# ReLU of layer two on ScalarE, attention dot products on TensorE, layer two of groups 1 to 3 in three f16 passes

**Profile.** How to read it: one execution, slowest core, us unless ns; L and a number is a source line. 1 busy time by engine, 2 the same in 40 slices (tenths; PEclk the granted TensorE clock), 3 DMA queues, 4 the chain that set the end, 5 groups by cost and what they waited for, 6 DMA issues and landing times.

```text
span 134.5 us, 1767 instructions; the slowest of 8 cores (133.2 to 134.5 us)
## 1 busy us (share of the span) xinstructions
PE 127.3 (95%) x535; PEld 63.8 (47%) x535; DVE 89.2 (66%) x291; ACT 59.6 (44%) x150; POOL 28.5 (21%) x37
## 2 busy tenths in 40 slices
PE   5897996999999999999999999999999999999990
PEld 2343642868663645433445553474444444444430
DVE  4799899999899767999962167547745350544222
ACT  3122481597667755234625933605263522442200
POOL 5745760020202020930200060002200003000210
PEclk9999999999999999999999999999999999999999
DMA  4999400000000000000010000000200000020002
GB/s 99 202 297 305 169 0 0 5 2 0 0 0 0 5 0 2 0 0 0 0 74 4 0 5 0 0 0 0 78 2 0 5 0 0 2 78 0 0 0 78
DMA packets 2041, 4.75 MB, mean 35 GB/s; under 512 B 232, under 2 KB 496, under 8 KB 2032
## 3 DMA queue, kind: packets, MB, share of 16 engines
q1 hardware_dynamic: 2016, 4.64, 11.5%
q10 hardware_dynamic: 16, 0.01, 0.1%
HBM read 3.60 MB, written 1.05 MB: 35 GB/s over the span
## 4 chain that ended last, share of the span: by engine, by line
PE 81%; DMA 8%; DVE 5%; SPq 3%; issue 1%
PE Z L467 21%; PE Y L476 21%; DMA tok_in<-in_tok_dram 8%; PE Z L453 5%; PE Z L454 5%; PE Z L457 5%; PE F L374 2%; PE F L363 2%; PE F L379 2%; PE F L360 1%; PE F L418 1%; PE F L356 1%; PE F L386 1%; PE F L411 1%; PE F L404 1%; PE F L347 1%
## 5 line engine op out<-in xcount | busy, mean ns | idle before, releaser
L775 DVE SCALAR_TENSOR_TENSOR h<-Z,neg_t,route 128x512 f32<-128x512 f32 x32 | 23.8, 749 | 21.8 <-PE Z L467 16.6
L570 ACT ACTIVATE h<-Z,t_col,s1u_col 128x512 f32<-128x512 f32 x32 | 24.3, 774 | 27.0 <-PE Z L457 26.9
L467 PE MATMUL Z<-h,e 128*128 128x512 f32 x64 | 32.5, 602 | 0.0
L476 PE MATMUL Y<-h,eo 128*128 128x512 f32 x64 | 32.1, 599 | 0.0
L476 PEld LDWEIGHTS Y<-h,eo 128*128 128x128 f32 x64 | 11.5, 190 | 9.0 <-issue 7.4
L339 PE MATMUL Y<-steady 128*128 128x512 bf16 x54 | 14.2, 409 | 1.4 <-DVE steady L757 1.4
L467 PEld LDWEIGHTS Z<-h,e 128*128 128x128 f32 x64 | 11.3, 190 | 8.0 <-issue 6.0
L823 POOL TENSOR_TENSOR residual<-residual,y_bias 128x512 f32<-128x512 f32 x4 | 5.1, 1266 | 39.0 <-ACT residual L529 24.4
L453 PE MATMUL Z<-x_hi,e_hi 128*128 128x512 f16 x32 | 12.2, 380 | 0.0
L454 PE MATMUL Z<-x_hi,e_lo 128*128 128x512 f16 x32 | 12.1, 379 | 0.0
L457 PE MATMUL Z<-x_lo,e_hi 128*128 128x512 f16 x32 | 12.1, 379 | 0.0
(11 more groups left out here) (154 smaller groups left out, 177.4 us busy)
## 6 DMA issues: line engine op xcount, KB each, us to landing
tok_in<-in_tok_dram SPq DMA_DIRECT2D x3, 384.0 KB, 11.3
out_dram<-out_sb SPq DMA_DIRECT2D x4, 256.0 KB, 2.0
e2t<-in_e2t_dram SPq DMA_DIRECT2D x1, 512.0 KB, 8.6
eo<-in_eo_dram SPq DMA_DIRECT2D x1, 512.0 KB, 9.9
e1t<-in_e1t_dram SPq DMA_DIRECT2D x1, 512.0 KB, 11.1
packed<-in_pack_dram SPq DMA_DIRECT2D x1, 265.0 KB, 6.0
tok_in<-in_tok_dram SPq DMA_DIRECT2D x1, 256.0 KB, 4.0
packed<-in_pack_dram SPq DMA_DIRECT2D x1, 168.5 KB, 3.1
```

Of the source, the lines that this page charges most:

```text
L467: pe.matmul(Z2[:, i % 2, :], e2[:, e, :], h1[d][:, :], start=True, stop=True).then_inc(s.z2_done, 1)
L476: pe.matmul(Y[:, :], eo[:, e, :], h2[d][:, :], start=(e == 0), stop=(e == NE - 1)).then_inc(s.y_done, 1)
L570: act.activation(h1[d][:, :], Z1[:, i % 2, :], ACT.Relu, bias=t_col[:, 0, e:e + 1], scale=s1u_col[:, e:e + 1]).then_inc(s.h1_ready, 1)
L775: dve.scalar_tensor_tensor(by_batch(h2[d]), Z2[:, i % 2, :].rearrange("p (b q) -> p b q", q=C), neg_t2[:, e:e + 1], route[g % 2][:, e, :]. ...
```

**Starting point.**

| | before |
|---|---|
| time, median of 3 runs | 136.71 us (136.21 to 136.75) |
| the profiled execution | 136.45 us, span 134.5 us |
| spans of the 8 cores | 133.2 to 134.5 us |
| PE busy | 127.3 us (95%) |
| DVE busy | 89.2 us (66%) |
| ACT busy | 59.6 us (44%) |
| POOL busy | 28.5 us (21%) |
| chain that ended last | PE 81%, DMA 8%, DVE 5% |

**Computes.**

```python
Whc = (layernorm(x) @ W).reshape(B, C, 64, 128)
e = leaky(Whc @ a, 0.2)                       # the attention dot products
out = softmax(adj_block * e, axis=-1) @ Whc
y = leaky(leaky(out @ W1 + b1, 0.01) @ W2 + b2, 0.01) @ W3 + b3
x = x + layernorm(y + out) * ln_g + ln_b
xn = layernorm(x)
w = softmax(mean_over_batch(xn) @ Wr + br)    # 8 experts
h = relu(bn1(xn @ E1[e] + c1))                # layer one
h = relu(bn2(h @ E2[e] + c2))                 # layer two
x = x + sum_e w[e] * (h @ Eo[e] + bo[e])      # layer three
```

**Patch.** ACT makes h2_relu out of Z2 (scale, bias, ReLU) and DVE multiplies it by the router weight; E2 then needs no scaling on POOL, no transposes on PE, and no c_row. The dot products of groups 0 to 2 are made by PE from a transposed x that ACT copies out; group 3 stays on DVE. L2 of steps 8 to 31 becomes three f16 passes: ACT rounds h1 to h1_hi, POOL makes h1_lo, and E2 is scaled and split once by the stages q_*, whose scales are made while the kernel runs. The input DMAs are reordered, and all the lists of stages are new. The filler matmuls fall from 54 to 39.

```diff
-            sp.dma_start(flat(e2t), e2t_in).then_inc(s.e2t_landed, 16)
+            sp.dma_start(flat(e1t), e1t_in).then_inc(s.e1_landed, 16)
+            sp.dma_start(flat(e2), e2_in).then_inc(s.e2_landed, 16)
+            sp.dma_start(tok_in[2][:, :], tok[2]).then_inc(s.tok2_landed, 16)
             sp.dma_start(flat(eo), eo_in).then_inc(s.eo_landed, 16)
-            sp.dma_start(flat(e1t), e1t_in).then_inc(s.e1_landed, 16)
-            sp.dma_start(tok_in[2][:, :], tok[2]).then_inc(s.tok2_landed, 16)
...
+                if name == "fx_turn":
+                    pe.wait_ge(s.ident_ready, 1)
+                    if ("a", g) in FREE:
+                        pe.wait_ge(*FREE[("a", g)])
+                    pe.wait_ge(s.x0_landed if g == 0 else tok_landed[g], 16)
+                    for b in range(GB):
+                        mm = pe.transpose(bank("a", g)[:, b * P:(b + 1) * P], x[g][:, b, :], ident[:, :])
+                    mm.then_inc(s.fx_turned, 1)
+                if name == "fdot":
+                    pe.wait_ge(s.w_ready, 1)
+                    pe.wait_ge(s.fx_ready, g + 1)
+                    for b in range(GB):
+                        mm = pe.matmul(bank("a", g)[:, b:b + 1], fx[g % 2][:, b * P:(b + 1) * P], wa_col, start=True, stop=True)
+                    mm.then_inc(s.fdot_done, 1)
...
                 if name == "L2":
                     e, d = i % NE, i % DEPTH
                     if i == 0:
-                        pe.wait_ge(s.e2_ready, 2)
+                        pe.wait_ge(s.e2_landed, 16)
                     if i == 1:
-                        pe.wait_ge(s.mlp2_linear, 3)
+                        pe.wait_ge(*MLP2_READ[2])
                     if i >= 2:
-                        pe.wait_ge(s.h2_ready, i - 1)
-                    pe.wait_ge(s.h1_ready, i + 1)
-                    pe.matmul(Z2[:, i % 2, :], e2[:, e, :], h1[d][:, :], start=True, stop=True).then_inc(s.z2_done, 1)
+                        pe.wait_ge(s.h2_relu_ready, i - 1)
+                    if i not in THREE_PASS:
+                        pe.wait_ge(s.h1_ready, i + 1)
+                        pe.matmul(Z2[:, i % 2, :], e2[:, e, :], h1[d][:, :], start=True, stop=True).then_inc(s.z2_done, 1)
+                    else:
+                        if RANK[i] == 1:
+                            pe.wait_ge(s.e2_hi_ready, 2)
+                            pe.wait_ge(s.e2_lo_ready, 2)
+                        pe.wait_ge(s.h1_hi_ready, RANK[i])
+                        pe.matmul(Z2[:, i % 2, :], e2_hi[:, e, :], h1_hi[d][:, :], start=True, stop=False)
+                        pe.matmul(Z2[:, i % 2, :], e2_lo[:, e, :], h1_hi[d][:, :], start=False, stop=False)
+                        pe.wait_ge(s.h1_lo_ready, RANK[i])
+                        pe.matmul(Z2[:, i % 2, :], e2_hi[:, e, :], h1_lo[d][:, :], start=False, stop=True
+                                  ).then_inc(s.z2_done, 1)
+
+                if name == "q_sum":
+                    if i == 0:
+                        pe.wait_ge(*MLP2_READ[1])
+                        pe.wait_ge(s.q_consts_ready, 1)
+                    else:
+                        pe.wait_ge(s.e2_inv_ready, 1)
+                    pe.wait_ge(s.e2_abs_ready, i + 1)
+                    pe.matmul(F[2][:, :], tiny[:, :], per_chunk(ones16[0:1, :]), start=True, stop=False)
+                    pe.matmul(F[2][:, :], fifth[:, :], half_of(e2_abs, i), start=False, stop=True).then_inc(s.q_summed, 1)
+                if name == "q_col":
+                    pe.wait_ge(s.e2_inv_ready, 2)
+                    for e in range(NE):
+                        mm = pe.matmul(F[2][:, e:e + 1], e2_abs[:, e, :], fifth[:, 0:1], start=True, stop=True)
+                    mm.then_inc(s.q_col_done, 1)
                 if name == "L3":
                     g, e, d = i // NE, i % NE, i % DEPTH
                     if i == 0:
...
+                if name == "fx":
+                    act.wait_ge(s.fx_turned, g + 1)
+                    if g >= 2:
+                        act.wait_ge(s.fdot_done, g - 1)
+                    act.activation(fx[g % 2][:, :], bank("a", g)[:, :], ACT.Copy).then_inc(s.fx_ready, 1)
...
+                    if RANK.get(i) == 1:
+                        act.wait_ge(s.h1_scale_ready, 1)
+                        act.wait_ge(s.h1_shift_ready, 1)
                     act.wait_ge(s.z1_done, i + 1)
                     if i >= DEPTH:
-                        act.wait_ge(s.z2_done, i - DEPTH + 1)
-                    act.activation(h1[d][:, :], Z1[:, i % 2, :], ACT.Relu, bias=t_col[:, 0, e:e + 1],
-                                   scale=s1u_col[:, e:e + 1]).then_inc(s.h1_ready, 1)
+                        if i - DEPTH in THREE_PASS:
+                            act.wait_ge(s.h1_lo_ready, RANK[i - DEPTH])
+                        else:
+                            act.wait_ge(s.z2_done, i - DEPTH + 1)
+                    scale, bias = (s1h_col[:, :], t1h_col[:, :]) if i in THREE_PASS else (s1u_col[:, :], t_col[:, 0, :])
+                    act.activation(h1[d][:, :], Z1[:, i % 2, :], ACT.Relu, bias=bias[:, e:e + 1], scale=scale[:, e:e + 1]
+                                   ).then_inc(s.h1_ready, 1)
+                if name == "h1_hi":
+                    act.wait_ge(s.h1_ready, i + 1)
+                    act.wait_ge(s.z2_done, i - DEPTH + 1)
+                    act.activation(h1_hi[i % DEPTH][:, :], h1[i % DEPTH][:, :], ACT.Copy).then_inc(s.h1_hi_ready, 1)
+                if name == "h2_relu":
+                    e = i % NE
+                    if RANK.get(i) == 1:
+                        act.wait_ge(s.s2h_ready, 1)
+                    act.wait_ge(s.z2_done, i + 1)
+                    if i >= RELU_DEPTH:
+                        act.wait_ge(s.h2_ready, i - RELU_DEPTH + 1)
+                    scale = s2h_col[:, :] if i in THREE_PASS else s_col[:, 1, :]
+                    act.activation(h2_relu[i % RELU_DEPTH][:, :], Z2[:, i % 2, :], ACT.Relu, bias=t_col[:, 1, e:e + 1],
+                                   scale=scale[:, e:e + 1]).then_inc(s.h2_relu_ready, 1)
+                if name == "q_abs":
+                    act.wait_ge(s.e2s_ready, i + 1)
+                    act.activation(half_of(e2_abs, i), half_of(e2s, i), ACT.Abs).then_inc(s.e2_abs_ready, 1)
+                if name == "q_hi":
+                    act.wait_ge(s.e2_scaled, i + 1)
+                    act.activation(half_of(e2_hi, i), half_of(e2s, i), ACT.Copy).then_inc(s.e2_hi_ready, 1)
 
...
+                if name == "fleaky":
+                    dve.wait_ge(s.fdot_done, g + 1)
+                    dve.tensor_copy(dots[g][:, :], bank("a", g)[:, 0:GB]).then_inc(s.dots_ready, 1)
+                    dve.wait_ge(s.dots_ready, g + 1)
+                    dve.scalar_tensor_tensor(factor[g][:, :], dots[g][:, :], ALPHA, dots[g][:, :], ALU.mult,
                                              ALU.max).then_inc(s.factor_leaky, 1)
...
 
+                if name == "q_scale":
+                    dve.wait_ge(s.s1u_ready, 1)
+                    dve.wait_ge(s.t_ready, 1)
+                    dve.scalar_tensor_tensor(reach[:, 0, :], s1u_col[:, :], -1.0, s1u_col[:, :], ALU.mult, ALU.max
+                                             ).then_inc(s.reach_ready, 1)
+                    dve.scalar_tensor_tensor(reach[:, 1, :], t_col[:, 0, :], -1.0, t_col[:, 0, :], ALU.mult, ALU.max
+                                             ).then_inc(s.reach_ready, 1)
+                    dve.wait_ge(s.reach_ready, 2)
+                    dve.scalar_tensor_tensor(bound[:, :], reach[:, 0, :], X_REACH, reach[:, 1, :], ALU.mult, ALU.add
+                                             ).then_inc(s.reach_added, 1)
+                    dve.wait_ge(s.reach_added, 1)
+                    dve.tensor_scalar(bound[:, :], bound[:, :], 1.0 / H1_TOP, 1e-30, ALU.mult, ALU.max
+                                      ).then_inc(s.bound_ready, 1)
+                    dve.wait_ge(s.bound_ready, 1)
+                    dve.reciprocal(inv_bound[:, :], bound[:, :]).then_inc(s.inv_bound_ready, 1)
+                    dve.wait_ge(s.inv_bound_ready, 1)
+                    dve.tensor_tensor(s1h_col[:, :], s1u_col[:, :], inv_bound[:, :], ALU.mult).then_inc(s.h1_scale_ready, 1)
+                    dve.tensor_tensor(t1h_col[:, :], t_col[:, 0, :], inv_bound[:, :], ALU.mult).then_inc(s.h1_shift_ready, 1)
+                if name == "q_inv":
+                    dve.wait_ge(s.q_summed, i + 1)
+                    dve.reciprocal(half_of(e2_inv, i), by_chunk(F[2])).then_inc(s.e2_inv_ready, 1)
+                if name == "q_s2":
+                    dve.wait_ge(s.q_col_done, 1)
+                    dve.tensor_tensor(s2h_col[:, :], s_col[:, 1, :], F[2][:, 0:NE], ALU.mult).then_inc(s.s2h_ready, 1)
                 if name == "h2":
                     g, e, d = i // NE, i % NE, i % DEPTH
-                    if i == 0:
-                        dve.wait_ge(s.neg_t2_ready, 1)
-                    dve.wait_ge(s.z2_done, i + 1)
```

(200 more changed lines are left out.)

108 lines of the change are left out of this document (40 added, 68 removed).

**After the run.** New time over old: 1.0403, so slower.

The changed kernel took 142.26 us, median of 4 runs (141.94 to 142.72), beside 136.48 us for the kernel before. The ratio is 1.0403, with a 95% interval of 1.0361 to 1.0446: slower by 5.8 us. The forecast was 133.7 us.

A forecast was written before the change was run, and what follows sets the result against it. PE was taken to bound the expert loop. From 136.7 us: minus 5.0 (f16 passes), plus 1.0 (column sums, transposition), minus 1.0 (earlier start), plus 2.0 (new PE waits) gave 133.7 us, range 129.5 to 138.5.

The forecast's parts named there:

- Three f16 passes in place of one f32 layer two in 24 steps: Expert loop on PE: 0.65 us for three f16 passes against 0.86 us for one f32 L2, saving 5.0 us.
- The scales: On PE, column sums of E2 plus one more transposition of x1 add about 1 us; scale stages move ahead of the loop.
- The expert loop was to start 1 us earlier: Ahead of the loop, 4.1 us of products leave DVE but other stages move in, so only 1 us was counted.
- ACT was to go to about 100 us busy: 32 ReLUs and 24 roundings add about 39 us to ACT, from 59.6 to about 100 us busy.
- the forecast's strongest way to a slower kernel: ACT becomes the pace: each of 24 steps waits about 0.25 us, 6 us instead of 2, giving 138 us.
- DVE's h2: In the expert loop, DVE's h2 instruction was to stay about as long as before.
- about 2 us of new waits: PE was to wait about 2 us more, on ACT's fixed list and on POOL's h1_lo.

**Why the prediction was wrong: f16 paid as forecast, but making its scales cost more.**

The main cause is the reciprocal. The f16 passes need scales of E2, which are made in mid-run by two reciprocals of 128 x 512 on DVE, of 3.35 us each, between the router's and the normalization's work of groups 0 and 1. With two copies of 0.68 us in their place and nothing else changed the kernel took 136.13 us instead of 142.26: 6.1 us, all of the loss against 136.5 us before. DVE's own work became 5.3 us shorter by it. PE was waiting for DVE there (2.18 us for the router's sums of group 0), and the granted clock fell after that gap (0.83 on average from 45 to 55 us, 1.00 without the reciprocals). What the low clock alone cost was not measured apart.

The Trainium skill, in VectorE: DVE Perf Modes, section "Walkthrough: the 8-slice pipeline in each mode", says that a reciprocal runs as an iterated divide with a repeat count of 8. The trace agrees in kind: the reciprocal took 3.35 us against 0.68 us for a copy of the same tile. An estimate by this count of the Trainium skill and the 0.96 GHz of the same page would be 4.27 us for 512 elements; the measured 3.35 us decides.

Point by point:

- Three f16 passes in place of one f32 layer two in 24 steps were to save 5.0 us on PE: right. From the first output addition to the last the kernel with f16 took 52.2 us, and with layer two back in f32 in the same order 56.7 us, so 4.5 us in a stretch that holds 20 of the 24 steps.
- The scales were to cost about 1 us on PE (the column sums of E2, together with one more transposition of x1), and on DVE no more than a part of the earlier start of the loop: this is the step that failed. The sum had no term for the two reciprocals of full width, which DVE runs as the loop starts and inside it, and they measured 6.1 us. In the trace before, a 128 x 4 reciprocal took 167 ns, like other instructions of that size. The one at 128 x 8 gave a hint that was not taken up: 204 ns, where two scalings of that shape took 161 and 171 ns.
- The expert loop was to start 1 us earlier: wrong in sign. It started at 40.0 us, before at 38.3 us. DVE lost the products of the attention dot products but waited 3.84 us for the first dot products, which pass from PE through a copy on ACT back to PE, behind filler matmuls; the weighted scores of group 0 came at 10.82 instead of 8.50 us. This is read from the traces, not tried alone.
- ACT was to go to about 100 us busy: right, 96.2 us. That it might set the pace, the forecast's strongest way to a slower kernel, was the wrong danger: with layer two back in f32, and so with 10 us less work on ACT between the first and the last output addition, that stretch got longer, not shorter. The saving of f16 on PE had arrived whole there (4.5 us, where 20 steps at 0.215 us make 4.3), which leaves no such delay by ACT.
- DVE's h2, the product with the router weight, was to stay about as long: missed. It went from 749 to 844 ns, and to 689 ns with POOL's low halves left out. It did no harm, since PE set the time where this happened.
- PE was to have about 2 us of new waits for ACT and for POOL's low halves of h1: near in size by luck, and wrong in mechanism. No recorded wait of PE is for a low half or for ACT. POOL's work stretched three instructions of the router in group 1 from 0.6 to 3.2 us and PE waited 3.19 us for them. Without the low halves the kernel took 139.42 us, 2.8 us less. Other POOL work stretches them too: with copies and without low halves PE still waited 1.0 us there.

On that last mechanism the Trainium skill, GPSIMD Engine Reference, section "Key points", says that GpSimd shares its SBUF interfaces with VectorE and contends with DVE instructions in a 2-port mode or with two SBUF inputs. The trace agrees: h2, which reads two SBUF tiles since the change, took 844 ns on average with POOL's low halves and 689 ns without.

With both costs out (copies in place of the reciprocals, no low halves), the kernel took 134.28 us, 2.4 us below the kernel before and near the 133.7 us that was forecast. That is partly luck, as its loop did not start earlier either (40.0 us), and it leaves out the low halves. With the whole f16 part undone and the ReLU on ACT and the dot products on PE kept, it took 136.83 us, the same as before within the interval. So as built the f16 part loses 5.4 us, and with its scales at the price of a copy and its low halves left out it won about 2.5 us.

**What to carry to other kernels.**

When work moves to a cheaper form, price the stages that prepare it by operation and width, on the engine that does them and at the place in its list where they stand: an elementwise instruction whose cost per element is unknown is no small change just because a narrow one was cheap. On an engine that feeds the router or the normalization, 3 us at the wrong place become idle PE and then a low clock. Before giving POOL elementwise work, look at which small DVE instructions on the critical chain will run beside it.

**What the runs showed of the hardware.**

- A DVE reciprocal of 128 x 512 f32 from PSUM took 3.35 us where a copy took 0.68 us; at 128 x 4, in the kernel before, it took 0.167 us. An estimate from the two widths is 6.3 ns an element, (3353 - 167) / 508.
- Tiny DVE instructions lasted until a POOL instruction ended: 64 x 8 took 0.93, 1.19 and 1.11 us beside POOL's 128 x 512 subtractions and additions, each ending within 0.1 us of the end of one, and 0.22, 0.22 and 0.16 us in group 0 with POOL idle.
- After 2.18 us without a matmul the f16 passes ran at the lower of the two clock levels, 0.43 us apart instead of 0.215, but not at once: the first three, from 43.98 us, were still 0.22 us apart, and those from 46.06 us were the slow ones.
